# A fused audio-tower layer on 8 cores: layer-norm work shared between ScalarE and GpSimd, x loads and turns reordered, idle matmuls paced

**Profile.** How to read it: one execution, slowest core, us unless ns; L and a number is a source line. 1 busy time by engine, 2 the same in 40 slices (tenths; PEclk the granted TensorE clock), 3 DMA queues, 4 the chain that set the end, 5 groups by cost and what they waited for, 6 DMA issues and landing times.

```text
span 292.5 us, 6922 instructions; the slowest of 8 cores (290.4 to 292.5 us)
## 1 busy us (share of the span) xinstructions
PE 284.1 (97%) x2561; PEld 258.8 (89%) x2561; DVE 243.1 (83%) x585; ACT 222.5 (76%) x451; POOL 208.3 (71%) x253
## 2 busy tenths in 40 slices
PE   7999969999999999999999999999999999999995
PEld 2688558999989998998999999899899999889995
DVE  3566987998999997999999799999979935757894
ACT  2565977887879896886889688779687988947751
POOL 7384036898778998679997666788787770268894
PEclk9999787988999999999999999999999999999998
DMA  6933000000000000000000000000000000000002
GB/s 146 293 78 72 1 2 0 3 0 0 2 2 0 2 2 2 0 2 1 2 1 2 3 0 0 2 2 0 3 0 2 1 2 2 0 2 1 2 17 52
DMA packets 6517, 5.19 MB, mean 18 GB/s; under 512 B 4589, under 2 KB 5973, under 8 KB 6485
## 3 DMA queue, kind: packets, MB, share of 16 engines
q1 hardware_dynamic: 5753, 4.19, 5.8%
q10 hardware_dynamic: 732, 0.58, 0.8%
HBM read 3.24 MB, written 0.51 MB: 13 GB/s over the span
## 4 chain that ended last, share of the span: by engine, by line
PE 88%; DVE 5%; ACT 2%; POOL 2%; issue 1%; POOLq 0%; DVEq 0%
PE ps L1151 44%; PE ps L1167 10%; PE ps L1054 7%; PE ps L1180 5%; PE ps L267 3%; PE ps L1094 2%; PE ps L1227 2%; PE ps L1085 2%; PE ps L1086 1%; PE ps L1116 1%; PE ps L1271 1%; PE ps L1047 1%; PE ps L1341 1%; PE ps L1124 1%; PE ps L1100 1%
## 5 line engine op out<-in xcount | busy, mean ns | idle before, releaser
L1698 POOL TENSOR_TENSOR Fl<-fx,Fh 128x496 fp32r<-128x496 f32 x94 | 116.8, 1254 | 35.6 <-DVE Fh L1925 32.6
L1151 PE MATMUL ps<-fkh,Fh 128*124 128x248 f32 x384 | 71.5, 294 | 0.0
L1936 DVE SCALAR_TENSOR_TENSOR fx<-fg,mix,ps 128x496 f32<-128x496 f32 x94 | 67.7, 722 | 0.2
L1390 ACT ACTIVATE ps<-fq,mix 128x496 f32<-128x496 f32 x96 | 65.2, 682 | 0.7 <-DVE fx L1936 0.4
L1151 PE MATMUL ps<-fkh,Fl 128*124 128x248 f32 x384 | 65.5, 279 | 0.0
L1151 PE MATMUL ps<-fkl,Fh 128*124 128x248 f32 x384 | 65.2, 279 | 0.0
L1925 DVE TENSOR_REDUCE Fh<-fx 128x496 fp32r<-128x496 f32 x89 | 58.9, 661 | 0.0
L1469 ACT COPY probT<-ps 124x496 f32<-124x496 f32 x64 | 36.7, 573 | 28.8 <-PE ps L1167 28.3
L1151 PEld LDWEIGHTS ps<-fkh,Fh 128*124 128x124 f32 x384 | 54.6, 188 | 1.8 <-issue 0.3
L2022 DVE TENSOR_REDUCE nmax<-ps 124x2 f32<-124x496 f32 x64 | 42.7, 668 | 14.3 <-PE ps L1151 14.1
L1460 ACT ACTIVATE prob<-ps,nmax 124x248 f32<-124x248 f32 x128 | 52.5, 464 | 2.4 <-DVE nmax L2022 2.1
(11 more groups left out here) (266 smaller groups left out, 495.6 us busy)
## 6 DMA issues: line engine op xcount, KB each, us to landing
xt<-in_x SPq DMA_DIRECT2D x3, 224.0 KB, 6.6
late<-in_late SPq DMA_DIRECT2D x1, 644.0 KB, 10.8
oT<-in_wall SPq DMA_DIRECT2D x1, 520.0 KB, 11.4
zs<-zh SPq DMA_DIRECT2D x8, 62.0 KB, 2.2
zs<-zl SPq DMA_DIRECT2D x8, 62.0 KB, 2.3
out_dram<-h_all SPq DMA_DIRECT2D x4, 112.0 KB
wf<-in_wf SPq DMA_DIRECT2D x1, 416.0 KB, 9.0
weights<-in_weights SPq DMA_DIRECT2D x1, 256.0 KB, 8.0
```

The lines of the kernel that those rows point to most:

```text
L1151: mm = pe.matmul(dst, F_[:, u % 2, o, ft, b * N + t * NT:b * N + (t + 1) * NT], k_[:, par, ft, b * N:(b + 1) * N], start=n == 0, stop=n == ...
L1390: nc.scalar.activation(part(n), fq[:, (par + shift) % 2, ft, :], ACT.Copy, scale=mix[:, 0, ft, head:head + 1]).then_inc(part_ready, 1)
L1698: gp.tensor_tensor(Fl[:, u % 2, o, ft, :], fx[:, k % 4], Fh[:, u % 2, o, ft, :].bitcast(F32), ALU.subtract).then_inc(lo_ready, 1)
L1936: nv.scalar_tensor_tensor(out=mixed_tile(n), in0=fg[:, (par + shift) % 2, ft, :], scalar=mix[:, 1, ft, head:head + 1], in1=part(n), op0=AL ...
```

**Starting point.**

| | before |
|---|---|
| median of 3 runs | 293.06 us |
| lowest of 3 runs | 292.32 us |
| profiled execution, its own time | 294.26 us |
| span of the profiled core (slowest of 8) | 292.5 us |
| spans of the eight cores | 290.4 to 292.5 us |
| granted TensorE clock, mean of each core | 0.969 to 0.978 |
| busy share PE / DVE / ACT / POOL | 97% / 83% / 76% / 71% |
| chain that ended last, by engine | PE 88%, DVE 5%, ACT 2%, POOL 2% |

**Task.**

```python
h = tok(x)       # xq, kq = sign(x), sign(kernel); y = conv1d(xq, kq, 3 taps) + bias
                 # h = (y - moving_mean) * rsqrt(moving_var + 1e-3) + beta
h = h + attn(layernorm(h))
h = h + ffn(layernorm(h))          # gelu, softmax gate, the chosen expert of 8

def layernorm(x):
    m, v = mean(x), var(x)
    return (x - m) / sqrt(v + 1e-5)

def attn(x):                       # n = 248 tokens, 8 heads of 8 channels
    q, k, v = x @ w_qkv.T + b_qkv
    qgr, kgr = qr(q), qr(k)        # per batch and head
    a = concat(q@k * s, (q@k)**2 * s, (qgr@kgr)**2 * s)   # 24 maps
    a = softmax(conv_w @ batchnorm(a) + conv_b)           # mixed to 8 heads
    return (a @ v) @ w_proj.T + b_proj
```

**Change tried.** The loads of x go out one after the other on the SyncE queue, and those of the weights behind them; the load of the third pair leaves the ScalarE queue. The turn of the second pair stands ahead of the first convolution, and the idle matmuls in between are fewer. GpSimd centers and scales the first and third pair. For the second and fourth, VectorE makes minus mean times inverse deviation (`scale_mean`), and ScalarE computes z in four instructions per pair (`normalise`). Inside the recursion, five idle matmuls at one place become three ahead of the weights' remainders and seven groups of two, each group waiting for a step of the recursion; one idle matmul is put inside the first `m_products`.

```diff
@@ -195,6 +195,8 @@
             mv = sb("mv", [NT, NTILE, 2], stack=st)
             rstd = sb("rstd", [NT, NTILE], stack=st)
             z = sb("z", [NT, NTILE, C], stack=st)
+            scaled_mean = sb("scaled_mean", [NT, NTILE], stack=st)
+            mean_scaled, z_scaled = sem("mean_scaled"), sem("z_scaled")
             qk = sb("qk", [NT, 2, 2, B, C], stack=st)
             centered = sb("centered", [NT, NTILE, C], stack=st)
             table = sb("table", [128, 1], stack=st)
@@ -249,9 +251,9 @@
                 load_x(sp, 0)
                 load_x_rest(sp)
                 load_x(sp, 1)
-                load(sp, "weights")
+                load_x(sp, 2)
                 load_x(sp, 3)
-                for pack in ("wf", "late", "wall"):
+                for pack in ("weights", "wf", "late", "wall"):
                     load(sp, pack)
 
                 for p in range(NP):
@@ -265,6 +267,11 @@
 
                     for _ in range(n):
                         pe.matmul(ps[:, Y_BANK + p, :], busy[:, 0:128], busy[:, 128:], start=True, stop=True)
+
+                def fill_front(n):
+
+                    for _ in range(n):
+                        pe.matmul(ps[:, X_BANK + 3, :], busy[:, 0:128], busy[:, 128:], start=True, stop=True)
 
                 def turn_x(p):
 
@@ -297,7 +304,7 @@
 
                     if p == 0:
                         pe.wait_ge(loaded["masks"], 16)
-                    pe.wait_ge(z_ready, p + 1)
+                    pe.wait_ge(z_scaled if p % 2 else z_ready, p // 2 + 1)
                     for b in range(2):
                         t = 4 * p + 2 * b
                         mm = pe.transpose(ps[:, X_BANK + p, b * NT:(b + 1) * NT], z[:, t:t + 2, :].rearrange("p t c -> p (t c)"),
@@ -344,18 +351,19 @@
                 keep_busy(16, 3)
                 pe.wait_ge(ident_ready, 1)
                 turn_x(0)
-                keep_busy(8, 3)
+                keep_busy(3, 3)
+                turn_x(1)
+                keep_busy(1, 3)
                 conv(0)
-                turn_x(1)
-                keep_busy(3, 3)
                 turn_x(2)
                 conv(1)
+                keep_busy(2, 3)
+                conv(2)
                 turn_x(3)
-                conv(2)
-                keep_busy(3, 3)
+                keep_busy(2, 3)
                 turn_z(0)
                 conv(3)
-                keep_busy(2, 0)
+                fill_front(3)
                 turn_z(1)
                 project(0)
                 turn_z(2)
@@ -408,6 +416,14 @@
                     at = slice(4 * p, 4 * p + 4)
                     nc.scalar.activation(rstd[:, at], mv[:, at, 1], ACT.Sqrt, bias=ln_eps[0:NT]).then_inc(std_ready, 1)
 
+                def normalise(p):
+
+                    act.wait_ge(mean_scaled, p // 2 + 1)
+                    for t in range(4 * p, 4 * p + 4):
+                        ins = nc.scalar.activation(z[:, t, :], h_all[:, t, :], ACT.Identity, bias=scaled_mean[:, t:t + 1],
+                                                   scale=rstd[:, t:t + 1])
+                    ins.then_inc(z_scaled, 1)
+
                 def split_z(p):
                     act.wait_ge(zT_ready, p + 1)
                     nc.scalar.copy(zh[:, p], ps[:, X_BANK + p, 0:N]).then_inc(zh_ready, 1)
@@ -427,23 +443,24 @@
 
                 for pack in ("chan", "masks", "kconv"):
                     load(act, pack)
-                load_x(act, 2)
                 table_load()
                 channel_std()
                 keep_x(0)
                 keep_x(1)
-                high_wqk()
                 keep_x(2)
                 deviation(0)
+                high_wqk()
+                keep_x(3)
                 high_bias()
-                keep_x(3)
                 deviation(1)
                 split_z(0)
+                normalise(1)
                 deviation(2)
+                split_z(1)
                 high_weights(Q_COLS)
-                split_z(1)
                 deviation(3)
                 split_z(2)
+                normalise(3)
                 keep_qk(0)
                 split_z(3)
                 keep_qk(1)
@@ -500,14 +517,14 @@
                 def norm(p):
 
                     at = slice(4 * p, 4 * p + 4)
-                    pool.wait_ge(centered_ready, p + 1)
+                    pool.wait_ge(centered_ready, p // 2 + 1)
                     pool.wait_ge(rstd_ready, p + 1)
                     gp.tensor_tensor(z[:, at, :], centered[:, at, :], rstd[:, at].unsqueeze(2).broadcast_to([NT, 4, C]),
                                      ALU.mult).then_inc(z_ready, 1)
 
                 def low_bias():
 
-                    pool.wait_ge(z_ready, 2)
+                    pool.wait_ge(z_ready, 1)
                     pool.wait_ge(act_hi, HI_BIAS)
                     at = slice(Y_LOW, Y_LOW + 1)
                     gp.tensor_tensor(qkb[at], cst["qk_bias"][at], qkb[at].bitcast(F32), ALU.subtract).then_inc(qkb_low, 1)
@@ -562,18 +579,14 @@
                     assert done[0] == MIXING_DONE, done[0]
                     pool.wait_ge(mixing_step, MIXING_DONE)
 
+                center(0)
+                norm(0)
                 pool.wait_ge(act_hi, HI_WQK)
                 subtract(wqkl[:], cst["wqk"], wqkh[:].bitcast(F32))
                 assert steps[0] == POOL_WQK_DONE, steps[0]
-                center(0)
-                norm(0)
-                center(1)
-                norm(1)
                 low_bias()
                 center(2)
                 norm(2)
-                center(3)
-                norm(3)
                 scale_factors()
                 twin_factor()
                 low_weights(slice(0, C), Q_COLS, HI_Q, POOL_Q_DONE)
@@ -651,6 +664,13 @@
                     at = slice(4 * p, 4 * p + 4)
                     nv.reciprocal(rstd[:, at], rstd[:, at]).then_inc(rstd_ready, 1)
 
+                def scale_mean(p):
+
+                    dve.wait_ge(rstd_ready, p + 1)
+                    at = slice(4 * p, 4 * p + 4)
+                    nv.scalar_tensor_tensor(out=scaled_mean[:, at], in0=mv[:, at, 0], scalar=-1.0, in1=rstd[:, at],
+                                            op0=ALU.mult, op1=ALU.mult).then_inc(mean_scaled, 1)
+
                 def split_z(p):
                     dve.wait_ge(zh_ready, p + 1)
                     nv.tensor_tensor(zl[:, p], ps[:, X_BANK + p, 0:N], zh[:, p].bitcast(F32), ALU.subtract
@@ -684,17 +704,18 @@
                 signs(0)
                 kernel_signs()
                 signs(1)
+                signs(2)
                 features(0)
-                signs(2)
                 moment_sums(0)
-                signs(3)
                 mean_variance(0)
                 features(1)
                 inverse(0)
+                signs(3)
                 moment_sums(1)
                 mean_variance(1)
                 features(2)
                 inverse(1)
+                scale_mean(1)
                 moment_sums(2)
                 mean_variance(2)
                 split_z(0)
@@ -702,8 +723,9 @@
                 features(3)
                 moment_sums(3)
                 mean_variance(3)
+                inverse(3)
+                scale_mean(3)
                 split_z(1)
-                inverse(3)
                 split_z(2)
                 split_z(3)
                 own_blocks(0)
@@ -845,6 +867,7 @@
             PIVOTS_DONE = 1 + 3 * (D - 1)
             SIGNS_BEGUN = PIVOTS_DONE + 13
             SIGNED = SIGNS_BEGUN + 4 * (D - 1) + 4
+            PACED_FILLS = (SIGNED - 12, SIGNED - 8, SIGNED - 4, SIGNED - 2, SIGNED, SIGNED + 1, SIGNED + 2)
 
             ka, v_raw = oT[:, 0, 0], oT[0:NT, 1, 1, PW - 4 * C:PW]
 
@@ -1265,6 +1288,8 @@
                         def m_products(bank, width, columns, done):
 
                             for n, js in enumerate(((0, 1, 2, 3, 8, 9, 10, 11), (4, 5, 6, 7))):
+                                if n and bank == M_BANK:
+                                    keep_busy(1, FILL_BANK)
                                 pe.wait_ge(spread_ready, n + 1)
                                 for j in js:
                                     for half in range(2):
@@ -1282,12 +1307,15 @@
                         pe.wait_ge(qs_high, 1)
                         pe.wait_ge(side_free, PROLOGUE.index(T_K3) + 1)
                         rest(R_QS, ((128, 0, qa[:], qs[:]),))
+                        keep_busy(3, FILL_BANK)
                         pe.wait_ge(expert_hi, 1)
                         pe.wait_ge(b_step, 1)
                         for n, (lo, hi) in enumerate(WALL_THIRDS):
                             rest(R_WALL + n, ((128, 0, packed["wall"][:, lo:hi], wlh_all[:, lo:hi]),))
-                        keep_busy(5, FILL_BANK)
                         pe.wait_ge(rest_free, RESTS_TAKEN[R_WALL + 2])
+                        for step in PACED_FILLS:
+                            pe.wait_ge(b_step, step)
+                            keep_busy(2, FILL_BANK)
```

**After the run.** New time over old: 1.0105, so slower.

| | before | after |
|---|---|---|
| median | 293.06 us | 295.91 us |
| ratio to before, 95% interval | | 1.0105, 1.009 to 1.012 |
| profiled execution, its own time | 294.26 us | 295.27 us |
| spans of the eight cores | 290.4 to 292.5 us | 290.9 to 293.5 us |
| mean span of the eight cores | 290.99 us | 292.39 us |

The changed kernel is 1% slower, and it is so at a higher mean clock. Each median includes one slow run (312.78 us before; 328.52 us after, where the cores of one die ran at a lower clock), and the ratio is that of the fast runs alone. The time is that of the slowest core, and the cores spread wider than before, so the rows of all eight are needed.

A forecast was written before the change was run, and what follows sets the result against it. The prediction took TensorE to bound the long loop, with savings in the first 50 us moving the rest forward: 293.06 - 0.6 (front stage) - 1.8 (recursion), about 290.6 us, range 287.8 to 293.4.

The forecast's parts named there:

- The bound: Whole kernel: TensorE bounds the unchanged long loop; anything saved in the first 50 us moves the rest of the span forward.
- The first convolution about 0.5 us sooner: Start of the front stage: four idle matmuls remain of eight (1.89 us), so the first convolution can start about 0.5 us sooner.
- The front stage 0.6 us shorter: Normalisation up to the last z: GpSimd has two pairs less and low weights off its path; 0.6 us left as gain.
- GpSimd's four pairs in a row: Front stage before the change: GpSimd paces the normalisation, low weights (0.97 us) then four pairs, last z ending at 19.10 us.
- part of the gain: Front stage: the fourth pair's mean and variance and four ScalarE instructions give back an unsized part of the gain.
- The paced matmuls keep the clock up: Recursion, ahead of the products: fourteen matmuls of about 0.21 us fill 2.9 us, so TensorE's clock most likely stays up.
- 1.8 us: Recursion: gain counted from a full clock, out of up to 3.45 us less TensorE work, part of it being waits.
- the gap of 2.44 us: Recursion: TensorE's idle time before the products, after five idle matmuls; the clock is low behind it.
- The strongest way to the other side, about 294 us: Clock falls in the products or later in the loop, weights land late, ScalarE's extra work delays copies: about 294 us.
- ScalarE's extra work: Part of the 294 us case: ScalarE's added work holds up the copies of q and k; no size of its own.
- The late weights: Part of the 294 us case: the weights land late behind x; no size of its own.

**Why the prediction was wrong.**

The main cause of the slowdown is that ScalarE normalises the second and fourth pair. It makes z of the fourth pair 1.1 us later (20.16 us instead of 19.04, mean of the cores), and leaves TensorE with 0.96 and 1.09 us of idle time ahead of the second pair's turn and projection, where before the longest pause was 0.47 us; at the second of them the clock fell on four cores of eight. With the normalisation given back to GpSimd, the second pair's low part back in its old place on VectorE and the rest of the change kept, the kernel took 292.64 us, 0.9996 of before (0.9973 to 1.0018). With ScalarE's normalisation kept and loads, turns and front idle matmuls put back, it took 294.66 us, 1.0063 (1.0043 to 1.0084), against 1.0105 (1.009 to 1.012) for the whole change; so the new order of loads, turns and front idle matmuls may have a share of 0.4%, but only where ScalarE normalises.

- **The bound (TensorE in the long loop, so what the first 50 us save or lose moves the end): right.** The first scores began 2.07 us later and the mean span grew by 1.40 us. The 0.7 us between them belongs to the profiled execution of before: from the first scores to the end its die 1, at a clock of 0.81 from 60 to 70 us, took 242.2 us, its die 0 took 240.9, and so did all cores after. That stretch was at 1.00 in every other kernel profiled here.
- **The first convolution about 0.5 us sooner: right.** It began 0.56 us sooner, and the first pair's z ended 1.39 us sooner.
- **The front stage 0.6 us shorter: wrong, and this is the step that failed.** In its place the stretch up to the recursion grew by 1.99 us (25.58 to 27.57, mean of the cores), 1.12 of them up to the last z and 0.87 behind it. The prediction took GpSimd's four pairs in a row for the pacemaker and counted ScalarE's part as giving back "part of the gain". No duration stood behind that term. ScalarE's four instructions take 1.43 us a pair, GpSimd's two took 1.2, and they are not beside the path: ScalarE also makes the deviation of the next pair, which had to wait for them, and then VectorE's inverse, the fourth pair's scale, mean and variance, and, by VectorE's new order, the second pair's low part (ready to start at 17.68 us, started at 19.08). With GpSimd for all pairs and the new loads and turns the last z came 0.28 us sooner than before, so even the gain in the rest was half of what was counted. VectorE's new order does not make the last z later, as it puts the fourth pair's inverse ahead of that low part; but it has a part in the 1.09 us that TensorE idles for the low part. VectorE stood idle from 18.41 to 18.78 us, so an estimate from these times is that in the old order the low part could have begun at 18.41 instead of 19.08, 0.67 us sooner. No run separates this from the four instructions, as the two were put back together.
- **The price of four small instructions could have been had.** The Trainium skill (ScalarE: Activation LUTs, What ACT_TABLE_LOAD costs) gives an ACTIVATE with a bias pointer 280 ns and 0.833 ns an element, 93 ns more for a scale pointer, and 93 ns of overlap between neighbours. For 64 elements that is an estimate of 426 ns for one and 1.43 us for four; the trace has a median of 426 ns for one and 1.43 us for four, so it agrees.
- **TensorE's clock in the front stage: not thought of.** The second pair's projection begins after idle time, and on core 4 the clock was 0.82 and then 0.50 from 15 to 25 us, where core 0 kept 1.00. From the last z to the recursion core 0 took 6.63 us, as before (6.54), and core 4 took 9.16. The slowest core sets the time: the four cores that fell ended at 292.5 to 293.5 us, the other four at 290.9 to 292.3. With twelve idle matmuls in the two gaps instead of three, the kernel took 294.36 us, 1.0058 (1.0039 to 1.0077), seven cores kept their clock from 15 to 25 us, and began the recursion 26.87 us in; the last z was as late as ever. So what remains with the two gaps filled is a loss of about 0.6%, of which the 1.2 us at the last z would be 0.4% (an estimate, 1.2 of 293), and the rest of the 1.05% went with the gaps and the falling clock. One core of the profiled execution had lost its clock ahead of the added matmuls (0.65 from 10 to 15 us) and began the recursion 29.42 us in. The Trainium skill (TensorE: Matmul & The Clock Gate, What's actually happening) says that activity releases the throttle, and that the window in which it is judged runs free of the kernel's start; that the same program fell on four cores of eight agrees with it.
- **The paced matmuls keep the clock up: right, but worth nothing here, where 1.8 us was counted.** The clock from 40 to 50 us, 0.63 and 0.68 on the slowest core before, was 1.00 on all cores. The prediction took the gap of 2.44 us for free and placed 2.9 us of matmuls in it, spread by the steps, at 0.21 us each, though five took 1.29 us (0.26 each); the fourteen took 3.43 us. Their start, though, hangs on the remainders of the weights being taken by ScalarE, by which time four of the seven steps have passed, and the others pass before TensorE comes to them; so all fourteen run in one piece and end after the first products could start. With the idle matmuls of the recursion alone changed, the kernel took 292.41 us, ratio 1.0002 (0.999 to 1.0013): 1.2 us later at the first products, 1.3 us sooner from there to the first scores. With one idle matmul a step instead of two the products started within 0.06 us of their input on seven cores, but the kernel took 295.1 us, 1.0068 (1.0036 to 1.0101), which is not clear of the changed kernel.
- **The strongest way to the other side, about 294 us: partly right.** The prediction had "ScalarE's extra work" and a falling clock in it, but placed the fall in the products or the loop; it came in the projections. The late weights were not a cause: with ScalarE's normalisation taken away and the new load order kept, the loss was gone (0.9996).

**What to carry to other kernels.**

Before work is moved to an engine that looks idle, price it there by instruction, and ask what stands behind it in that engine's order: here 1.43 us on ScalarE held the next pair's deviation and all that hung on it. Idle matmuls that wait for steps are paced only if everything ahead of them in TensorE's order is done by the first step; otherwise they run in one piece and delay the work that they should lead up to. In a kernel timed by its slowest core, look at the same milestone on all cores: an idle gap that costs one core nothing can cost another 2.5 us.

**What the runs showed of the hardware that was not expected.**

- The same program with the same idle gaps (0.96 and 1.09 us on all eight cores) kept TensorE's clock on four cores and lost it on four (1.00 against 0.50 from 20 to 25 us on cores 0 and 4).
- Being busy did not by itself keep the clock up: inside an unbroken group of fourteen idle matmuls, after an idle time of 1.42 us, it fell on one core of eight (4.98 us instead of 3.43). The same happened on one core each, after 1.43 us, in two more of the five profiled kernels with this group (with GpSimd normalising all pairs, and with loads and turns as before).
- In the profiled execution of before, all eight cores had a granted clock of 0.81 from 58.5 to 59.5 us, a third value beside the two levels. The cores of die 0 were at 1.00 again from 66 to 71 us, with TensorE busy all the time (5.00 of 5.00 us); those of die 1 were still at 0.81 there. No other profile here has it from 60 to 70 us. The Trainium skill (TensorE: Matmul & The Clock Gate, Seeing it yourself) tells of a peak-current limiter that takes a whole die to 13/16 of the clock and holds it while the load lasts. The 0.81 agrees with that ratio; that it ended under full load on die 0 does not agree with the holding, and no run here shows its cause.
